# Cross network over gathered embeddings: the start's weight transfers are sent at other points, and TensorE warms longer

**Profiler page.** One profiled execution on the slowest core, in us unless ns is written; L12 is line 12 of the kernel. 1 busy time (PEld: TensorE's weight loads), 2 busy tenths in 40 slices (PEclk: granted clock), 3 DMA queues, 4 the chain that ended last, 5 costly groups with the idle time before them and its releaser, 6 DMA issues.

```text
span 674.5 us, 10368 instructions
## 1 busy us (share of the span) xinstructions
PE 652.9 (97%) x2900; PEld 499.9 (74%) x2900; DVE 510.2 (76%) x1330; ACT 460.6 (68%) x1604; POOL 459.7 (68%) x437
## 2 busy tenths in 40 slices
PE   3798999999999999999999999999999999999998
PEld 2486767777798777768689686777779777776877
DVE  4288788979846688888892688898984678888880
ACT  2176768777755786969593596868774578786971
POOL 6768797878764587878874469787865458644540
PEclk9699999999999999999999999999999999999999
DMA  5616734032230231415050040504132032130000
GB/s 155 182 44 173 264 79 139 8 104 45 66 81 3 75 72 24 122 23 123 7 139 8 8 133 9 134 13 113 35 83 64 3 98 50 42 103 1 1 1 1
DMA packets 45967, 47.64 MB, mean 71 GB/s; under 512 B 17686, under 2 KB 30213, under 8 KB 45782
## 3 DMA queue, kind: packets, MB, share of 16 engines
q1 hardware_dynamic: 39423, 43.81, 23.7%
q0 software_dynamic: 5664, 1.38, 2.7%
q10 hardware_dynamic: 823, 1.80, 0.9%
HBM read 40.40 MB, written 5.24 MB: 68 GB/s over the span
## 4 chain that ended last, share of the span: by engine, by line
PE 93%; DMA 3%; SPq 1%; ACT 1%; POOL 1%; issue 1%; ACTq 0%; DVE 0%
PE ring L624 21%; PE ring L625 21%; PE ring L626 21%; PE cur_ps L663 14%; PE aux L682 5%; PE aux L676 5%; PE aux L694 2%; DMA z<-x_by_field 1%; PE aux L642 1%; PE aux L699 1%; POOL eg L325 1%; SPq L256 1%; DMA x_by_field<-eg 1%; PE cur_ps L651 1%; DMA eg<-tables,idx 1%
## 5 line engine op out<-in xcount | busy, mean ns | idle before, releaser
L371 ACT ACTIVATE prod<-ring,xr 128x128 f32<-128x128 f32 x1472 | 413.6, 375 | 129.1 <-PE ring L626 119.8
L521 DVE SCALAR_TENSOR_TENSOR prod<-ring,xr,prod 128x128 f32<-128x128 f32 x1024 | 286.0, 343 | 109.8 <-PE ring L626 88.4
L624 PE MATMUL ring<-w1hi,chi 128*128 128x512 f32 (+1 forms) x640 | 305.2, 477 | 0.9 <-DVE clo L507 0.9
L625 PE MATMUL ring<-w1lo,chi 128*128 128x512 f32 (+1 forms) x640 | 250.3, 391 | 0.0
L626 PE MATMUL ring<-w1hi,clo 128*128 128x512 f32 (+1 forms) x640 | 250.1, 391 | 0.0
L325 POOL DMA_INDIRECT eg<-tables,idx x177 | 189.7, 1072 | 48.9 <-issue 48.3
L624 PEld LDWEIGHTS ring<-w1hi,chi 128*128 128x128 f32 x640 | 120.9, 189 | 50.1 <-issue 22.1
L625 PEld LDWEIGHTS ring<-w1lo,chi 128*128 128x128 f32 x640 | 121.4, 190 | 47.7 <-issue 21.6
L626 PEld LDWEIGHTS ring<-w1hi,clo 128*128 128x128 f32 x640 | 120.8, 189 | 26.0
L334 POOL TENSOR_TENSOR prod<-prod 128x512 f32<-128x512 f32 x64 | 94.7, 1479 | 55.0 <-DVE prod L521 55.0
L337 POOL TENSOR_TENSOR prod<-prod 128x512 f32<-128x512 f32 x64 | 88.2, 1378 | 44.3 <-DVE prod L521 40.7
(11 more groups left out here) (65 smaller groups left out, 235.9 us busy)
## 6 DMA issues: line engine op xcount, KB each, us to landing
z<-x_by_field SPq DMA_DIRECT2D x105, 240.0 KB, 5.6
a<-x_by_field SPq DMA_DIRECT2D x15, 240.0 KB
x_by_field<-eg SPq DMA_DIRECT2D x30, 110.0 KB
eg<-tables,idx POOLq DMA_INDIRECT x177, 2.6
w_sb<-w SPq DMA_DIRECT2D x1, 2496.0 KB, 9.7
xbd<-xr SPq DMA_DIRECT2D x128, 10.0 KB
x_by_field<-eg SPq DMA_DIRECT2D x15, 100.0 KB
z<-x_by_field SPq DMA_DIRECT2D x11, 120.0 KB, 3.0
```

Of the source, the lines that this page charges most:

```text
L371: ins = nc.scalar.activation(prod[:, t % 2, FQ * k + i, :], bank(t, q)[:, i * H:(i + 1) * H], ACT.Copy, scale=xr[:, g % 2, n, f:f + 1])
L521: ins = nc.vector.scalar_tensor_tensor(out=v, in0=bank(t, q)[:, i * H:(i + 1) * H], scalar=xr[:, g % 2, n, f:f + 1], in1=v, op0=ALU.mult, ...
L624: nc.tensor.matmul(o, chi[:, g % 2, c], w1hi[:, w], start=True, stop=False)
L625: nc.tensor.matmul(o, chi[:, g % 2, c], w1lo[:, w], start=False, stop=False)
```

**Timings so far.**

| | us |
|---|---|
| median of three | 677.1 (677.04 to 677.64) |
| profiled execution | 676.36, span 674.5 |
| PE busy | 652.9 (97%) |
| DVE, ACT, POOL busy | 510.2, 460.6, 459.7 |
| first half's rows stored, its loads begin to be issued | 17.48 |
| warming products run | 10.68 to 19.76 |
| `a3` of the first half used by TensorE | 22.76 |
| products of the first half's z: starts | 22.65, 23.66, 26.34, 28.11 |
| `chi` of the first half | 30.96 |
| first product of layer 1 | 31.86 |
| first multiplication on ScalarE | 33.62 |

**Reference program.**

```python
def _L0_rec_ref(inputs, f0, f1, f2):
    x0 = inputs
    xk = inputs
    outs = []
    for W in filters:                      # f0 (39*39,128), f1 and f2 (128*39,128)
        b, f, d = x0.shape
        g = xk.shape[1]
        z = jnp.einsum('bfd,bgd->bfgd', x0, xk).reshape(b, f * g, d)
        cur = jnp.einsum('bpd,pm->bmd', z, W)
        outs.append(cur)
        xk = cur
    result = jnp.concatenate(outs, axis=1)
    return jnp.sum(result, axis=-1)
...
z = _L0_rec_ref(e, L0_rec_f0, L0_rec_f1, L0_rec_f2)
h = jnp.concatenate([z, dense_ctx], axis=1)
h = jnp.maximum(h @ W_top1 + b_top1, 0.0)
h = jnp.maximum(h @ W_top2 + b_top2, 0.0)
y = h @ W_top3
```

**Patch.** The wait for the ids to land, ahead of the weights' transfers on SyncE and ScalarE, is gone: SyncE goes on at once, and ScalarE waits for a semaphore that SyncE raises when the ids' transfer has been issued. ScalarE now issues and converts parts 0, 1 and 2 ahead of the first half's loads, and VectorE makes part 2 of `w1lo` ahead of the first half's products. SyncE issues part 3 after all z loads of the first half have landed; its conversions stay behind `chi` and `clo`. The last batch of warming products has 14 instead of 8.

```diff
--- before.py
+++ after.py
@@ -64,7 +64,7 @@
 L0_AT_0 = (27, 29, 30, 32, 33, 35, 36)
 CHI_AFTER_0, CLO_AFTER_0, SUM_AFTER_0 = 21, 14, 15
 W1_PARTS = [(0, 10), (10, 20), (20, 30), (30, 39)]
-WARM = (14, 8, 8)
+WARM = (14, 8, 14)
 
 
 def fields(q):
@@ -173,6 +173,7 @@
         y_sb = sb("y_sb", [1, B])
 
         idx_in = sem("idx_in")
+        idx_sent = sem("idx_sent")
         rest_in = sem("rest_in")
         const_in = sem("const_in")
         w0_in = sem("w0_in")
@@ -256,15 +257,16 @@
                     sp.dma_start(xbd[rows, u, :, b, :], xr[rows, u, :, :]).then_inc(xbd_in[u], 16)
 
             sp.dma_start(idx_raw[:, :, 0:2 * HSLOTS], ids0).then_inc(idx_in, 16)
-            sp.wait_ge(idx_in, 16)
+            sp.sem_inc(idx_sent, 1)
             sp.dma_start(w0a_st, w0a).then_inc(w0_in, 16)
             sp.dma_start(w0b_st, w0b).then_inc(w0_in, 16)
             sp.dma_start(ident[:, :], eye).then_inc(const_in, 16)
             sp.dma_start(idx_raw[:, :, 2 * HSLOTS:], ids).then_inc(rest_in, 16)
             for h in range(2):
                 if h:
-                    for i in (2, 3):
-                        w1_load(sp, i)
+                    for c, (j0, j1) in enumerate(PAIRS):
+                        sp.wait_ge(half_b_in[0][c], (j1 - j0) * 16)
+                    w1_load(sp, 3)
                 lo, hi = h * HC, (h + 1) * HC
                 sp.wait_ge(half_gathered[h], HSLOTS * 16)
                 for i in range(COPIES):
@@ -424,10 +426,10 @@
                 act.wait_ge(w1_in[i], 16)
                 nc.scalar.activation(w1hi[:, lo * H:hi * H], w1_stage[:, lo * H:hi * H], ACT.Copy).then_inc(w1hi_done, 1)
 
-            act.wait_ge(idx_in, 16)
-            for i in (0, 1):
+            act.wait_ge(idx_sent, 1)
+            for i in (0, 1, 2):
                 w1_load(act, i)
-            for i in (0, 1):
+            for i in (0, 1, 2):
                 w1hi_out(i)
             act.wait_ge(half_out[0], COPIES * 16)
             act.dma_start(a3[:, 0, 0:HC], x_first(0, 0, HC)).then_inc(half_a3_in[0], 16)
@@ -437,8 +439,7 @@
                         act.dma_start(z[:, 0, j, 0:HC], x_dram[0, COPIES * j:COPIES * j + KP, 0:HC]).then_inc(half_b_in[0][c], 16)
             r_half_out(0)
             chi_out(0, 0)
-            for i in (2, 3):
-                w1hi_out(i)
+            w1hi_out(3)
             act.wait_ge(w0_done, 1)
             for t in range(NT):
                 g, n = divmod(t, GT)
@@ -563,11 +564,11 @@
             dve.wait_ge(w0_in, 32)
             nc.vector.tensor_tensor(w0_sb[:, :], w0a_st, w0b_st, ALU.add).then_inc(w0_done, 1)
             w1lo_out(1)
+            w1lo_out(2)
             for c in range(len(PAIRS)):
                 half_products(0, c)
             clo_out(0, 0)
-            for i in (2, 3):
-                w1lo_out(i)
+            w1lo_out(3)
             for t in range(NT):
                 g, n = divmod(t, GT)
                 for k in range(len(DVE_Q)):
```

**Outcome.** The kernel now needs 0.51% less time.

The kernel after takes 673.49 us (median; 671.75 to 675.28) against 676.98 us before in the same comparison. The ratio is 0.9949, 95% interval 0.9936 to 0.9961: faster by 3.5 us.

A forecast was written before the change was run, and what follows sets the result against it. The prediction took TensorE as the limit from about 36 us (97% of the span), so only the start could gain: 3 + 1 + 1.1 - 1 = 4.1 us off, giving 673.0 us, range 670.8 to 676.0.

The forecast's parts named there:

- z loads, 3 us off the path: First half's z loads before layer 0: without weights beside them, 3.5 to 4 us instead of 7.01, about 3 us off.
- The gathers keep their pace: Gathers at the start, ahead of the first half's store: claimed not to slow down when the weights go out earlier.
- Clock, 1 us off layer 0 by longer warming: Layer 0 on TensorE: longer warming shortens the pause before it; up to 1.9 of 3.86 us off, counted as 1 us.
- One conversion less ahead of ScalarE, 1.1 us: Ahead of ScalarE's first multiplication: two weight conversions, 2.31 us, become one, 1.1 us off.
- Part 3 late, 1 us given back: Layer 1 weights: part 3, issued near 24 us, lands near 28, later than chi is ready; costs about 1 us.
- What is saved at the start reaches the end: Whole kernel: savings until layer 1's first products should reach the end, as TensorE is the limit from about 36 us.
- a bound in the second half's loads: Second half's loads: said to come just in time for the summed saving of 4.1 us.
- The rival, a kernel slower at 679 us: Start: crowded DMA delays last gather and part 2's conversion ahead of ScalarE's loads; 2 us lost, 679 us; slower 0.07.

**Why the prediction was right.**

The forecast was 673.0 us and the time is 673.49. The main cause of the gain is that no layer 1 weights travel any more beside the first half's z rows. With the old order of the four weight parts put back, and the early issue and the longer warming kept, the kernel takes 676.49 us, a ratio of 0.9998 to the kernel before. With only the last part let go at once again (576 KB beside the z rows) it takes 676.07 us, so the hold on that part is worth about 2 of the 3.5 us. The size of the total was right, and in part by luck: the sum left out 1 us that the gathers lost, counted 1.1 us that was hidden, and placed the clock's share in the wrong stretch and with the wrong cause. Of its four terms only the first was what it was taken for.

- **z loads, 3 us off the path: right.** The wait for them fell from 7.01 to 3.97 us, and the last product of z starts near 25.2 us (three in a row from 23.88) instead of 28.11. With the pauses of TensorE filled with idle products in the kernel before and in the kernel after, so that the clock hardly plays a part, the two differ by 2.9 us (674.96 and 672.08). The Trainium skill, "DMA: Bandwidth & Descriptors", section "Issuing engines are not separate DMA queues", says that transfers started by ScalarE, SyncE or GpSimd end up on the same DMA engines and interleave. The trace agrees: the z loads issued by ScalarE took 7.0 us to land beside weights issued by SyncE, and 4.0 us without them.
- **"The gathers keep their pace": wrong.** With part 2 beside them the last gather of the first half landed at 15.73 us instead of 14.61 and the store ended 1.0 us later. With part 2 back in its place it landed at 13.87 us; with part 2 early but all weights issued only behind the ids, it landed at 15.72. Four more kernels with part 2 early show 15.1 to 15.6 us, so against the kernel before the cost is 0.5 to 1.1 us. It is the bytes of part 2 that crowd the gathers, not the earlier start.
- **Clock, 1 us off layer 0 by longer warming: the warming saved nothing.** With 8 products in the last batch the changed kernel takes 673.11 us; 14 products alone in the kernel before take 677.95 (ratio 1.0014). And layer 0 saved nothing in the profile of the kernel after, since the clock was at 0.50 from 25 to 28.5 us: its last twelve contractions took 4.56 us, against 2.86 us where the clock was held. The gain from the clock came behind it: from 32 to 36 us TensorE got 19 matmuls through instead of 11, and at 0.23 us from start to start at full clock those eight are about 1.9 us (an estimate). The stretch at half clock, about 13 us in the kernel before, was about 7 us with the longer warming alone, and 3.5 us with the new order of the parts, with 8 warming products as with 14. In the new order the z rows come together and TensorE works through twelve contractions in a row; that this brings the clock back sooner is likely but not shown by itself. Filling the pauses of the kernel before, with its loads as late as ever, brings it from 677.0 to 674.96 us, so 1.5 us (by the ratio) to 2 us of its time lay in the clock. The Trainium skill, "TensorE: Matmul & The Clock Gate", section "HAM oscillation — how this bites in real kernels", describes matmuls that run slow again after each wait for a DMA. The trace agrees in part: the granted clock of 0.50 began, in the kernel before in a wait of 3.0 us for a3, in the kernel after just behind one of 1.6 us for z. But not after each wait: with the last part not held back, TensorE waited 1.71 and 1.40 us for a3 and z, and the clock stayed at 1.00.
- **One conversion less ahead of ScalarE, 1.1 us: nothing.** With that conversion put back behind chi, but the load left early, the time is 672.80 us. ScalarE starts 0.4 us later and catches up: its first twenty multiplications follow each other without a pause, while in the kernel after it waits between them for TensorE's products.
- **Part 3 late, 1 us given back: nothing in the profile of the kernel after.** It was issued at 24.79 us and its conversion, behind chi at 29.20, waited for no transfer. The sum had put chi about 4 us earlier than in the kernel before, near 27 us, and where chi did come then, the term was real: in the two profiled executions with chi at 27.18 and 27.44 us (the wait for the ids put back; TensorE's pauses filled) the conversion waited 0.89 and 1.41 us for part 3. So this term and the conversion's, of about equal size, cancelled by chance.
- **"What is saved at the start reaches the end": nearly.** The first product of layer 1 comes 1.76 us earlier (30.10 us), the second half's `xr` 3.37 us earlier (39.62 instead of 42.99), the end of the profiled span 2.7 us. But an earlier chi alone doesn't always reach the end. In the profile of the kernel with the wait for the ids put back chi came 2.0 us earlier still (27.18 us), and the span was 671.9 us against 671.8: GpSimd issued the gathers of group 1 until 38.9 us, and its sums of the first tile, which VectorE and behind it TensorE waited for, came after them. In the kernel after GpSimd was through with these gathers at 36.75 us, and with TensorE's pauses filled at 36.5 us, where chi at 27.44 us gave a span of 669.8 us. So this bound moves from execution to execution, and one profile of each kernel can't say how often it acts. The prediction had looked for a bound in the second half's loads.
- **The rival, a kernel slower at 679 us because part 2's conversion would delay ScalarE's loads**, did not come about: part 2 was converted by 16.2 us, and the loads went out at 18.48 us.

How the gain divides between earlier data and the clock is not settled to better than about 1 us, since the loads' timing sets TensorE's pauses and the pauses set the clock: at a clock held by idle products the data are worth 2.3 to 2.9 us, while the single runs, if time is fitted to mean clock with one slope for all kernels, would leave only 0.6 us between the two kernels at equal clock (at 0.997, two executions of the kernel before took 674.1 and 674.5 us, and the median of seven of the kernel after is 673.6). The first changes the kernel and holds the clock, and the second only sorts what happened, so more weight is on the first.

**What to carry to other kernels.**

A large load that nobody needs yet should not leave just ahead of, or beside, small loads that a chain waits for: hold it back behind their landing, or send it before the stretch in which they travel. Ask in the same step which other transfers then share its new place (here the gathers, 0.5 to 1.1 us). Before adding up savings at a start, look at the streams of the other engines for the next bound, and look whether a moved operation's engine had waits that would have hidden it.

**What the runs showed of the hardware.**

- A pause of TensorE of only 1.6 us (23.03 to 24.62 us, after nearly full use until 23) was followed by a granted clock of 0.50 in the kernel after; in the kernel with the wait for the ids put back, whose pauses there were 0.5, 0.5 and 0.9 us, the clock did not fall. The length of a pause doesn't decide it alone: with the last part not held back the pauses were 1.71 us (21.3 to 23.0) and 1.40 us (25.5 to 26.9), and the clock stayed at 1.00 there; it fell near 53 us, behind a wait of 2.00 us for group 1's a3. The same kernel differs from run to run: the kernel after had a mean clock of 0.997 in 7 runs and 1.000 in 6, and those medians differ by 1.4 us. So differences between variants of such a start need many runs, and the mean clock beside each.
- In the kernel before the clock stayed at 0.50 for about 13 us although TensorE was busy for 3.48 of the 4 us from 23 to 27 and 3.98 of the 5 us from 27 to 32; it rose only after it had worked without a pause from 31.86 to about 35.4 us.
